# The last block of the FFN takes its last three F tiles of layer 2 row tile by row tile

**Trace summary.** The page is one execution under the profiler, slowest core; times in us unless marked ns, Lnnn a source line. Parts: engine busy times, 40 slices in busy tenths (PEclk is TensorE's granted clock), DMA queues, the critical chain, the costliest instruction groups (busy, mean ns, idle before and its releaser), DMA issues.

```text
span 302.8 us, 4135 instructions
## 1 busy us (share of the span) xinstructions
PE 282.9 (93%) x1388; PEld 227.2 (75%) x1388; DVE 193.5 (64%) x449; ACT 136.1 (45%) x241; POOL 76.2 (25%) x83
## 2 busy tenths in 40 slices
PE   8689999999997498799999999999999999999991
PEld 3468778778775387698888888888888888888870
DVE  3779888769789967976573644457864354443441
ACT  4658628538458123746757324332343333432210
POOL 3343632621435807720730000001400000000004
PEclk9999999999999779999999999999999999999998
DMA  6992972953960023220000000000300000000003
GB/s 199 352 374 73 347 256 109 375 212 117 384 228 37 35 88 105 68 74 2 6 4 2 0 0 0 0 0 0 141 0 1 0 0 0 0 0 0 0 0 139
DMA packets 13055, 28.21 MB, mean 93 GB/s; under 512 B 1320, under 2 KB 2088, under 8 KB 12528
## 3 DMA queue, kind: packets, MB, share of 16 engines
q1 hardware_dynamic: 11584, 24.02, 22.0%
q0 software_dynamic: 1456, 4.00, 4.1%
HBM read 21.59 MB, written 6.43 MB: 93 GB/s over the span
## 4 chain that ended last, share of the span: by engine, by line
PE 80%; DVE 8%; DMA 5%; issue 2%; POOL 2%; ACT 2%; POOLq 0%; SPq 0%; DVEq 0%
PE E L936 11%; PE E L938 11%; PE E L937 11%; PE X L936 9%; PE X L937 9%; PE X L938 8%; PE P L938 5%; PE P L937 5%; PE P L936 5%; DMA ctx_raw<-in_ctxT 3%; PE P L962 2%; PE P L969 2%; DMA xrow<-out,id_get 1%; PE X L976 1%; PE T L976 1%
## 5 line engine op out<-in xcount | busy, mean ns | idle before, releaser
L481 ACT ACTIVATE att<-E,b1c 128x512 f32<-128x512 f32 (+2 forms) x38 | 23.5, 620 | 70.7 <-PE E L938 70.6
L389 POOL DMA_INDIRECT out<-xrow,id_put x8 | 8.6, 1070 | 136.5 <-DVE xrow L858 134.6
L474 ACT ACTIVATE w_hi<-w_raw 128x512 fp32r<-128x512 f32 (+1 forms) x38 | 23.6, 628 | 38.5 <-PE P L938 38.1
L816 DVE TENSOR_TENSOR w_lo<-w_raw,w_hi 128x512 fp32r<-128x512 f32 x32 | 22.0, 688 | 17.0 <-ACT w_hi L474 17.0
L936 PE MATMUL X<-attT_hi,xT_hi 128*128 128x512 f32 x64 | 27.1, 423 | 4.0 <-DVE xrow L642 4.0
L320 POOL TENSOR_TENSOR xT_lo<-xT_raw,xT_hi 128x512 fp32r<-128x512 f32 x16 | 20.4, 1291 | 35.3 <-ACT xT_hi L410 35.3
L811 DVE TENSOR_TENSOR w_lo<-w_raw,w_hi 128x512 fp32r<-128x512 f32 x34 | 23.3, 686 | 6.4 <-ACT w_hi L471 6.1
L937 PE MATMUL X<-attT_lo,xT_hi 128*128 128x512 f32 x64 | 25.9, 405 | 0.0
L938 PE MATMUL X<-attT_hi,xT_lo 128*128 128x512 f32 x64 | 25.8, 402 | 0.0
L936 PE MATMUL E<-xT_hi,w_hi 128*128 128x512 f32 x64 | 24.9, 389 | 0.0
L937 PE MATMUL E<-xT_lo,w_hi 128*128 128x512 f32 x64 | 24.9, 389 | 0.0
(11 more groups left out here) (224 smaller groups left out, 701.1 us busy)
## 6 DMA issues: line engine op xcount, KB each, us to landing
xT_raw<-in_xT SPq DMA_DIRECT2D x4, 1024.0 KB, 5.3
xrow<-in_x SPq DMA_DIRECT2D x4, 1024.0 KB, 7.5
w_raw<-in_w1T SPq DMA_DIRECT2D x4, 1024.0 KB, 9.7
w_raw<-in_w2T SPq DMA_DIRECT2D x4, 1024.0 KB, 12.4
out<-xrow SPq DMA_DIRECT2D x16, 256.0 KB, 3.5
ctx_raw<-in_ctxT SPq DMA_DIRECT2D x3, 512.0 KB, 4.5
ctx_raw<-in_ctxT SPq DMA_DIRECT2D x2, 256.0 KB, 3.5
wqk_raw<-in_wqkT SPq DMA_DIRECT2D x1, 256.0 KB, 3.1
```

What stands on the lines that cost most here:

```text
L389: pool.indirect_dma_start(out_rows[:, :], bass.IndirectOffsetOnAxis(ap=id_put[:, r:r + 1], axis=0), xg[:, r, :], None, bounds_check=N - 1, ...
L474: act.activation(w2_hi[:, slot], w2_raw[:, bass.ds(f, 1), :].rearrange("p a h -> p (a h)"), ACT.Copy).then_inc(w2_hi_ok, 1)
L481: act.activation(g[:, slot, cols], h_ps[slot][:, cols], ACT.Gelu, bias=b1c[:, bass.ds(f, 1)]).then_inc(gelu_ok, 1)
L816: dve.tensor_tensor(w2_lo[:, slot], w2_raw[:, bass.ds(f, 1), :].rearrange("p a h -> p (a h)"), f32(w2_hi[:, slot]), ALU.subtract).then_inc ...
```

**Timings so far.**

| | before |
|---|---|
| median of 3 runs | 305.36 us (305.34 to 306.07) |
| profiled execution, own time | 304.58 us |
| its span | 302.8 us |
| mean granted TensorE clock | 0.985 of full speed |
| TensorE matmul busy | 282.9 us, 93% of the span |
| TensorE weight load busy | 227.2 us, 75% |
| VectorE busy | 193.5 us, 64% |
| ScalarE busy | 136.1 us, 45% |
| GpSimd busy | 76.2 us, 25% |

**Reference program.**

```python
def _L0_ffn_ref(hidden_states, router_w, w1, b1, w2, b2):
    E, K, CAP, H, F = 8, 2, 128, 512, 2048
    x = hidden_states.reshape(-1, H)                       # 2048 tokens
    probs = softmax(x @ router_w.T)
    top_p, top_i = top_k(probs, K)
    ...                                                    # dest: a token's place among 8 * 128 rows
    buf = zeros((E * CAP, H)).at[dest_m].set(x[token_idx], mode='drop')
    h = gelu(buf @ w1.T + b1) @ w2.T + b2                  # the same w1 and w2 for every expert
    gathered = where(keep[:, None], h[where(keep, dest, 0)], 0.0) * probs_flat[:, None]
    return zeros_like(x).at[token_idx].add(gathered)

x = x + attention_part(layernorm(x), ctx_1024, Wq, bq, Wk, bk)
x = x + _L0_ffn_ref(layernorm(x), router_w, w1, b1, w2, b2)
```

**Modification.** In the last block, the F tiles 13, 14 and 15 are done together by a new function `layer2_very_last`, after layer 1 of F tile 15. F tile 15's g goes to a third pair of buffers (in `ctx_hi` and `ctx_lo`), and its part of w2 to w2's slot 2. Layer 1 of F tile 15 now stands ahead of layer 2 of F tile 13 in TensorE's program. `acc_done` and `l2_done` are raised at other places; the number of matmuls is the same.

```diff
--- before.py
+++ after.py
@@ -168,7 +168,8 @@
 
         xg = xrow[:, :, :, :].rearrange("p a t h -> p (a t) h")
         xgT_hi, xgT_lo = [attT_hi, xT_hi], [attT_lo, xT_lo]
-        g_hi, g_lo = qk_hi, qk_lo
+
+        g_hi, g_lo = ([pair[0][:, :], pair[1][:, :], c[:, 0, :]] for pair, c in ((qk_hi, ctx_hi), (qk_lo, ctx_lo)))
         g = att[:, 0:2, :]
         xn = lambda r: att[:, 2 + r % 2, :]
 
@@ -578,8 +579,12 @@
                 with act.Fori(HEAD[k] // 2, FT // 2 - 1) as j:
                     step(s0 + 2 * j, 2 * j, 0)
                     step(s0 + 2 * j + 1, 2 * j + 1, 1)
-                step(s0 + FT - 2, FT - 2, 0)
-                step(s0 + FT - 1, FT - 1, 1)
+                if k < NB - 1:
+                    step(s0 + FT - 2, FT - 2, 0)
+                    step(s0 + FT - 1, FT - 1, 1)
+                else:
+                    hi_w2(s0 + FT - 1, FT - 1, 2)
+                    gelu(s0 + FT - 1, FT - 1, 1)
 
         @block.vector
         def _(dve):
@@ -816,13 +821,14 @@
                 dve.tensor_tensor(w2_lo[:, slot], w2_raw[:, bass.ds(f, 1), :].rearrange("p a h -> p (a h)"),
                                   f32(w2_hi[:, slot]), ALU.subtract).then_inc(w2_lo_ok, 1)
 
-            def split_g(s, slot, cols=slice(0, BLK)):
+            def split_g(s, slot, cols=slice(0, BLK), to=None):
+                to = slot if to is None else to
                 dve.wait_ge(gelu_ok, s + 1)
-                if not isinstance(s, int) or s >= 2:
+                if to < 2 and (not isinstance(s, int) or s >= 2):
                     dve.wait_ge(l2_done, s - 1)
-                dve.tensor_copy(g_hi[slot][:, cols], g[:, slot, cols]).then_inc(g_hi_ok, 1)
+                dve.tensor_copy(g_hi[to][:, cols], g[:, slot, cols]).then_inc(g_hi_ok, 1)
                 dve.wait_ge(g_hi_ok, s + 1)
-                dve.tensor_tensor(g_lo[slot][:, cols], g[:, slot, cols], f32(g_hi[slot][:, cols]), ALU.subtract).then_inc(g_lo_ok, 1)
+                dve.tensor_tensor(g_lo[to][:, cols], g[:, slot, cols], f32(g_hi[to][:, cols]), ALU.subtract).then_inc(g_lo_ok, 1)
 
             def logits_of_ranks():
 
@@ -853,7 +859,8 @@
             def output(k, i):
                 r = k * TB + i
 
-                dve.wait_ge(*((acc_done, (TB - 1) * k + i + 1) if i < TB - 1 else (l2_done, EARLY + FT * (k + 1))))
+                last_l2 = EARLY + FT * (k + 1) - (2 if k == NB - 1 else 0)
+                dve.wait_ge(*((acc_done, (TB - 1) * k + i + 1) if i < TB - 1 else (l2_done, last_l2)))
                 dve.wait_ge(base_ok, r + 1)
                 dve.scalar_tensor_tensor(out=xg[:, r, :], in0=acc[i][:, :], scalar=wg[:, r:r + 1], in1=xg[:, r, :],
                                          op0=ALU.mult, op1=ALU.add).then_inc(y_ok, 1)
@@ -913,8 +920,8 @@
                     base(0)
                     base(1)
                 if end:
-                    lo_w2(s0 + FT - 1, FT - 1, 1)
-                    split_g(s0 + FT - 1, 1)
+                    lo_w2(s0 + FT - 1, FT - 1, 2)
+                    split_g(s0 + FT - 1, 1, to=2)
                 else:
                     step(s0 + FT - 2, FT - 2, 0)
                 if k == 0:
@@ -1147,6 +1154,27 @@
                 layer2_tile(0, TB - 1, False, False).then_inc(l2_done, 1)
                 layer2_tile(1, TB - 1, False, True).then_inc(l2_done, 1)
 
+            def layer2_very_last(s):
+
+                def piece(i, n):
+                    if i == 0:
+                        pe.wait_ge(g_lo_ok, s + n + 1)
+                        w2_split(s + n)
+                    return layer2_tile((1, 0, 2)[n], i, False, n == 2)
+
+                piece(0, 0)
+                piece(0, 1)
+                piece(1, 0)
+                piece(0, 2).then_inc(acc_done, 1)
+                piece(1, 1)
+                piece(1, 2).then_inc(acc_done, 1)
+                piece(2, 0)
+                piece(2, 1)
+                piece(2, 2).then_inc(acc_done, 1)
+                piece(3, 0)
+                piece(3, 1)
+                piece(3, 2).then_inc(l2_done, 1)
+
             pe.wait_ge(xg0_lo_ok, 1)
             layer1_at(0)
             for s in range(EARLY - 2):
@@ -1169,15 +1197,22 @@
                     if k < NB - 1 and f in (2, 4):
                         transpose_rows(TB * (k + 1) + f - 2)
                         transpose_rows(TB * (k + 1) + f - 1)
-                with pe.Fori(HEAD[k] // 2, FT // 2 - 1) as j:
+                end = k == NB - 1
+                with pe.Fori(HEAD[k] // 2, FT // 2 - 1 - end) as j:
                     layer1_block(s0 + 2 * j + 1, 1, k)
                     layer2(s0 + 2 * j, 0)
                     layer1_block(s0 + 2 * j + 2, 0, k)
                     layer2(s0 + 2 * j + 1, 1)
-                layer1_at(s0 + FT - 1)
-                if k < NB - 1:
+                if end:
+                    layer1_at(s0 + FT - 3)
+                    layer2_at(s0 + FT - 4)
+                    layer1_at(s0 + FT - 2)
+                    layer1_at(s0 + FT - 1)
+                    layer2_very_last(s0 + FT - 3)
+                else:
+                    layer1_at(s0 + FT - 1)
                     layer1_at(s0 + FT)
-                layer2_last(s0 + FT - 2)
+                    layer2_last(s0 + FT - 2)
 
 
 def kernel(x, ctx_1024, L0_xattn_Wq, L0_xattn_bq, L0_xattn_Wk, L0_xattn_bk, L0_ffn_router_w, L0_ffn_w1, L0_ffn_b1,
```

**Effect.** New time over old: 0.9926, so faster.

| | before | after |
|---|---|---|
| median, 22 runs each | 306.56 us (304.12 to 308.32) | 303.88 us (302.7 to 307.49) |
| ratio after/before, 95% interval | | 0.9926 (0.9901 to 0.995) |
| profiled execution, own time | 304.58 us | 302.74 us |
| its span | 302.84 us | 300.99 us |
| start of the last matmul | 295.78 us | 295.08 us |

The change makes the kernel faster: 306.56 x (1 - 0.9926) = 2.3 us, with an interval of 1.5 to 3.0 us. The ratios and intervals of this document leave out the few executions in a slower state of the chip (here the one of 307.49 us), so they need not be the quotient of the medians, which here lie 2.68 us apart. The two profiled executions differ by 1.84 us (304.58 - 302.74). Their spans, given here to 0.01 us as the traces hold them, differ by 1.85 us: 1.15 us of it lies behind the last matmul, and 0.70 us ahead of it.

What follows compares the result with a forecast made beforehand. The prediction took TensorE to bound the FFN, but GpSimd's four scatters, 1.29 us apart, the very end. The last scatter starting at 297.75 instead of 298.89 gave 305.36 - 1.14 = 304.2 us, range 303.7 to 304.8 us.

Steps and rivals of the forecast that it cites:

- TensorE's last matmul and VectorE's last output keep their places: End of the last block: no new wait expected, last matmul still starting at 295.78 us, last output still ending at 296.95.
- The wait of 0.35 us for the last g stays: TensorE before the first use of F tile 15's g: the 0.35 us wait for VectorE's split stays, nine matmuls between.
- The accumulators finish nine matmuls (2.0 us) apart: Last block's layer 2: accumulators finish one by one, 2.0 us apart, slower than GpSimd's pace of 1.29 us per scatter.
- The first three scatters are over when the fourth accumulator is done: GpSimd in the last block: three scatters are over by the fourth accumulator, so the last no longer waits behind the third.
- The last scatter starts 0.80 us after the last output: GpSimd at the end: delay of 0.80 us as in the first block, so a start at 297.75 instead of 298.89.
- Sum of 1.14 us: Whole kernel: 1.14 us less, from the last scatter starting at 297.75 instead of 298.89 with the same landing time after issue.
- The predicted time of 304.2 us: Whole kernel: 305.36 - 1.14 = 304.2 us, range 303.7 to 304.8; faster by over 0.3% had a chance of 0.68.
- The start of the sum, 305.36 us: Whole kernel: the time before the change from which the prediction subtracted 1.14 us.

**Why the prediction was right, and where a term was not.**

The main cause of the outcome is the queue of scatters on GpSimd: it is worth 1.15 us at the end of the trace, of 2.3 us by which the timed executions differ. Before the change, the last block's four accumulators were finished within 2.7 us of each other, but GpSimd starts one indirect DMA every 1.29 us, so the last scatter started 2.69 us after VectorE began the last output. With the accumulators finished 1.4 to 2.0 us apart, it starts 1.55 us after it. The stretch behind the last matmul shrank from 7.06 to 5.91 us, and in a second execution of the changed kernel it was 5.91 us again. Both ways of testing it agree. With only the order of the last matmuls put back, and all else of the change kept, the stretch was 7.07 us, and the kernel took 0.9992 of the time before (0.9952 to 1.0032). With the order of before and three of the last block's scatters left out, it was 5.80 us, and the kernel took 0.9968 of the time before (0.9933 to 1.0003). Neither interval is narrow enough to show 1.1 us by itself; the traces do.

Point by point:

- *TensorE's last matmul and VectorE's last output keep their places.* Right. Measured from the first block's first scatter, the last matmul starts after 85.24 us before and 85.25 us after.
- *The wait of 0.35 us for the last g stays, since nine matmuls still cover it.* Right: the weight load shows 0.35 us again. With 21 matmuls ahead of it instead of nine (the kernel with the order put back) the wait is gone, and TensorE ends 0.22 us earlier and not 0.35.
- *The accumulators finish nine matmuls (2.0 us) apart.* Right for the last three (outputs at 291.43, 293.47 and 295.51 us). Between the first and the second there are only six matmuls, and the outputs are 1.39 us apart. It cost nothing, as 1.39 is still over the 1.29 us of a scatter.
- *The first three scatters are over when the fourth accumulator is done.* Missed in a detail: the third ran until 295.99 us, and the fourth output began at 295.51. It ended at 296.26, and only then is the fourth scatter wanted, so nothing waited.
- *The last scatter starts 0.80 us after the last output.* Right: 297.06 - 296.26 = 0.80. It was read off the first block's last scatter, which lay close to the queue's pace: the scatter ahead of it had started at 213.51 us, and 1.29 us after that is 214.80, only 0.06 us ahead of its own start at 214.86.
- *Sum of 1.14 us.* Right: the trace gives 1.15 at the end. The scatter's start moved by 1.14 (2.69 - 1.55), and from there to the end of the span it was 3.95 us before and 3.93 after.
- *The predicted time of 304.2 us.* The measured 303.88 lies in its range of 303.7 to 304.8, but by luck, as two errors nearly cancel. The start of the sum, 305.36 us, was a median of three runs and 1.2 us lower than that of 22 (306.56). The gain was timed as 2.3 us (interval 1.5 to 3.0), twice the term of 1.14 us. No step of the prediction looked at how far executions of one program lie apart.

What the other 1.1 us of the timed gain are stays open. In the two profiled executions, the difference that isn't at the end is 0.70 us. It is there at 113 us already, and 0.66 us of it lie in twelve matmuls between 104 and 110 us, in a stretch where TensorE was granted 0.72 of its full clock before the change and 0.86 after. That isn't the change's doing: the changed kernel with its old matmul order had 0.72 too, and the kernel before with three scatters left out had 0.86, with the same times for these matmuls (4.83 and 4.17 us). The changed program itself, profiled twice, lay 4 us apart at the same place, with the end equal to 0.01 us.

Whole executions show the clock too. Of the 22 timed ones of the changed kernel, the four with a mean granted clock of 0.981 took 305.62 to 307.49 us, and the other 18, at 0.985 or more, 302.70 to 305.43 us. The clocks of the 22 timed executions of the kernel before weren't kept, so whether they had more of the low ones can't be told. Timed again beside other runs of the kernel before, the changed kernel took 0.9942 of the time before, with an interval from 0.9898 to 0.9986, that is 0.4 to 3.1 us less, which holds the 1.1 us. So the excess may be no more than the spread of the part before 113 us. But the interval of the first comparison leaves 1.1 us out, so a small effect of the changed program on its early part isn't excluded, and it wasn't isolated.

The Trainium skill bears on two of these readings. The page Perfetto Trace Analysis, section "DMA Instruction — SWDGE (GPSIMD)", says that the recorded end of such a DMA is the end of descriptor generation and not that of the transfer; the traces agree: after the change the last scatter's record ends at 298.04 us, and its packets move only between 298.4 and 299.6 us. The page DMA: Bandwidth & Descriptors, section "Anatomy of one DMA — SWDGE (gpsimd) path", has a fit of 2.0 us plus the bytes over 436 GB/s, by which an estimate for one scatter of 128 rows of 2 KB is 2.6 us; the trace has 2.7 us from issue to landing, before and after.

**What to carry to other kernels.**

When several results are finished close together at a kernel's end, compare the distance between them with the pace of the engine that issues their stores, here 1.29 us per indirect DMA on GpSimd. If the pace is the longer one, reorder the producer so that each result is finished at least that far ahead of the next; the work need not shrink, and with nine matmuls between the last two nothing but the last store's own latency is left behind the last output. To size such a gain, measure between two points inside the trace, since whole executions of this kernel spread over 4 us and the gain is 1.15. Where two profiles differ ahead of all that was changed, compare the granted clock stretch by stretch before looking for a cause in the program; the mean over the span hid it here, at 0.985 in both.

**What the runs showed of the hardware.**

- Two executions of one program differed by 4 us, and the difference came from the first 113 us. In the slower one a load of the context landed later (its split started 1.77 us later), and the next twelve matmuls ran at a lower granted clock and took 4.18 instead of 2.61 us. The stretch from the first block's first scatter to the last matmul was 85.24 or 85.25 us in the four profiles of kernels that keep TensorE's wait for the last g.
- Matmuls of 128x512 started 0.43 us apart at the lower level of the granted clock and 0.23 us apart at the higher one. Twelve of them, which stand between a wait of 4.0 us and the first gather, took 4.83 us from first to last start in two profiles and 4.17, 4.17 and 4.09 us in the other three.
- A wait of 0.35 us on TensorE's weight load is worth less when it is taken away: 0.22 us in the matmuls' own starts, in one pair of profiles. Around such a wait two steps from start to start took 0.65 us (292.16 to 292.81 in the kernel before), and two dense ones take 0.45.
- With three scatters begun within 4 us ahead of it, the last one took 3.93 to 3.95 us from its start to the end of the span, in four profiles, and without them 3.83, in one. So their transfers cost about 0.1 us; what they cost besides was GpSimd's time for issuing them.
